# Scores by key in 18 units instead of 20: two diagonal key blocks share a unit and a probability buffer

### What is the reference?

```python
# x: (8, 1024, 256) float32; weights 256x256; FFN hidden size 768, integer weights times 1/127
xn = _layernorm(x, axis=-1)
# attention: b=8, s=1024, h=16 heads, dk=16
Q, K, V = (einsum('bsd,ed->bse', xn, w) for w in (wq, wk, wv))     # split in 16 heads
Q, K = _apply_rope(Q, sin, cos), _apply_rope(K, sin, cos)
scores = einsum('bhqd,bhkd->bhqk', Q, K) / sqrt(dk)
scores = where(tril, scores, -inf)                                  # causal
attn = einsum('bhqk,bhkd->bhqd', softmax(scores), V)
s = einsum('bse,de->bsd', attn, wo)
# feed-forward, of the same xn
g = _silu(einsum('bsh,dh->bsd', silu(gate) * up, wd))
return x + s * g
```

### Which lines change?

`key_steps()` replaces the rule of one key block a step. In each half the first key blocks, up to and with the first of the diagonal, have a step each as before; the second diagonal block (384 queries wide) and the last (128 wide) now form one step of 512 columns, and the third (256 wide) has its own. The exponentials of a group come in 18 units, all of 1024 elements a partition, instead of 20 of 1024, 768 and 512 elements; times V has 10 steps instead of 12, one of which in each half does two key blocks. The columns that TensorE computes and multiplies are the same. The probability buffer of a step is counted over the groups (`(g * NSTEP + s) % 4`). The masks of a group go from 12 to 14, since the two diagonal blocks of the joint unit are masked apart, head by head. ORDER has 36 turns, 18 of each kind and none empty, and all places are new. SHIFT (how many maxima units of the group after next are done early) goes from 8 to 7. In the first phase the constants for the masks and the filling of `ks` change places between two blocks of GpSimd's program; the filling writes 32 bits at a time with the same bit pattern, and the first peeked unit waits for the constants.

```diff
--- before.py
+++ after.py
...
 MAX_UNIT = 2.0 ** 15
+MAX_UNITS = struct.unpack("f", struct.pack("I", 0x78007800))[0]
...
@@ -243,25 +245,9 @@
                 ch(pool.memset(vs[:, :, :, :], 0.0))
                 ch(pool.memset(vs[:, :, :, DK:DK + 1], 1.0))
 
-                def constants():
-                    ch = Chain(pool, s_c)
-
-                    ch(pool.memset(pick[:, :, :], 0.0))
-                    ch(pool.memset(future[:, :, :, :], 0.0))
...
-                    ch(pool.memset(exp_table[:, :], 0.0))
-
+                for g in range(NG):
+                    pool.memset(keep["ks"][g].rearrange("p j s -> p (j s)").bitcast(F32), MAX_UNITS).then_inc(s_ones, 1)
                 inverse_root(pool, (0, 0))
-                constants()
                 low_tokens(pool, (0, 0))
 
...
@@ -525,8 +511,24 @@
             def _(pool):
                 for s in (rot_add, part_lo[1], lo_pool):
                     s.start(pool)
-                for g in range(NG):
-                    pool.memset(keep["ks"][g][:, :, :], MAX_UNIT).then_inc(s_ones, 1)
+                def constants():
+                    ch = Chain(pool, s_c)
+
+                    ch(pool.memset(pick[:, :, :], 0.0))
+                    ch(pool.memset(future[:, :, :, :], 0.0))
+                    for turned, base in ((0, 0), (1, TILE), (1, -TILE)):
...
+
+                constants()
...
@@ -623,6 +625,8 @@
                             pe.wait_ge(t_lo.sem, t_lo.after(nxt(step)))
                         if u:
                             pe.wait_ge(keep["max_dve"].sem, keep["max_dve"].after((0, 0), u))
+                        else:
+                            pe.wait_ge(s_c, 9)
                         queries_by_keys(pe, ps, keep, s_held, (0, 0), u, T0)
 
                 def transposes(step):
@@ -721,15 +725,28 @@
 PEEKED = sum(len(p) for p in PEEKS)
 
 
+def key_steps():
+
+
+    steps = []
+    for c in range(S // CH):
+        d = c * CT
+        for blocks in [[kb] for kb in range(d + 1)] + [[d + 1, d + 3], [d + 2]]:
+            pieces, at = [], 0
+            for kb in blocks:
+                lo = max(kb * P, c * CH)
+                pieces.append((kb, lo, at, (c + 1) * CH - lo))
+                at += pieces[-1][3]
+            steps.append((c, pieces, at))
+    return steps
+
+
 def key_units():
 
     units = []
-    for c in range(S // CH):
-        for kb in range((c + 1) * CT):
-            lo = max(kb * P, c * CH)
-            w = (c + 1) * CH - lo
-            n = min(PAIR, CH // w)
-            units += [(kb, lo, w, tuple(range(j, j + n))) for j in range(0, PAIR, n)]
+    for s, (c, pieces, w) in enumerate(key_steps()):
+        n = CH // w
+        units += [(s, tuple(range(j, j + n))) for j in range(0, PAIR, n)]
     return units
 
 
@@ -807,14 +824,17 @@
     q_parts_d, k_parts_d, v_d, gate_d = scratch
     ident, identh, woT, escale, oscale = (keep[n] for n in ("ident", "identh", "woT", "escale", "oscale"))
     pick, future, exp_table, s_c = keep["pick"], keep["future"], keep["exp_table"], keep["s_c"]
-    MAXU, EXPU = query_units(), key_units()
+    MAXU, EXPU, STEPS = query_units(), key_units(), key_steps()
     NM, NU = len(MAXU), len(EXPU)
-    SHIFT = 8
+    SHIFT = 7
     PROBS = 4
     TILES = 4
-    NSTEP = sum((c + 1) * CT for c in range(S // CH))
-    diag_units = [u for u, (kb, lo, w, hs) in enumerate(EXPU) if lo == kb * P]
-    ND = len(diag_units)
+    NSTEP = len(STEPS)
+    HALF_STEPS = sum(c == 0 for c, pieces, w in STEPS)
+    diagonal = lambda s: [at for kb, lo, at, w in STEPS[s][1] if lo == kb * P]
+    diag_units = [u for u, (s, hs) in enumerate(EXPU) if diagonal(s)]
+    assert NG * NSTEP % PROBS == 0
+    ND = sum(len(diagonal(EXPU[u][0])) for u in diag_units)
     ctx = ExitStack()
     with ctx:
         sb = lambda n, s, d: ctx.enter_context(nc.sbuf_tensor(n, s, d))
@@ -887,7 +907,7 @@
             return 2 * (turn % SLOTS)
 
 
-        ORDER = "EMEMEMEMEMEMEMEMEMEMEEMEEMEEMEMEMEMEM-M"
+        ORDER = "EMEMEEMMEMEMMEMEMEEMEEMEMEMEMEMMEMEM"
         E_TURN, M_TURN = ([t for t, kind in enumerate(ORDER) if kind == k] for k in "EM")
         TURNS = len(ORDER)
         assert TURNS % SLOTS == 0 and len(E_TURN) == NU and len(M_TURN) == NM
@@ -942,29 +962,26 @@
 
                 return 2 * (SLOTS - 1) + i % 2
 
-            def key_step(u):
-                kb, lo, w, hs = EXPU[u]
-                c = lo // CH
-                return (CT if c else 0) + kb if c else kb
-
-            last_of = {}
-            for u in range(NU):
-                last_of[key_step(u)] = u
-
-
-            V_AT = (9, 13, 15, 15, 20, 23, 26, 34, 37, TURNS + 1, TURNS + 3, TURNS + 7)
+            last_of = {s: u for u, (s, hs) in enumerate(EXPU)}
+
+            def probs(step, s):
+
+                return pr[(step[1] * NSTEP + s) % PROBS]
+
+
+            V_AT = (9, 14, 16, 23, 26, 30, 33, TURNS + 1, TURNS + 4, TURNS + 6)
             late = [s for s in range(NSTEP) if V_AT[s] >= TURNS]
-            TAKE1, OUT1, NORM1 = 3, 17, 9
-            TAKE0, OUT0, NORM0 = 8, 23, 10
-            MAXT, NEG, SPLIT_AT = 27, 11, 16
-            HALVE, ADD = (0, 9), (8, 19)
-            TR, EV, WO, MUL = (5, 29), (2, 16), (7, 32), (7, 17)
-
-
-            V_BEFORE, V_LAST = (0, 1, 1), (3, 5, 6, 7, 9, 11, 13, 15, 17, 19, NU, NU)
-            TR_LAST, WO_LAST = (2, 5, 8, 12, 13, 16, 17), (4, 7, 10, 14, 15, 18, 19)
+            TAKE1, OUT1, NORM1 = 3, 17, 8
+            TAKE0, OUT0, NORM0 = 7, 20, 9
+            MAXT, NEG, SPLIT_AT = 27, 12, 12
+            HALVE, ADD = (0, 5), (7, 17)
+            TR, EV, WO, MUL = (7, 29), (4, 16), (11, 35), (5, 17)
+
+
+            V_BEFORE, V_LAST = (0, 1, 1), (3, 5, 7, 10, 11, 12, 14, 16, NU, NU)
+            TR_LAST, WO_LAST = (2, 5, 8, 12, 13, 15, 16), (4, 7, 10, 14, 15, 17, 17)
             OUT1_LAST, OUT0_LAST, TAKE1_LAST, TAKE0_LAST = 4, 9, 2, 8
-            HALVE_LAST, ADD_LAST = (-1, 1, 5, 11, 11, 12, 13), (6, 8, 10, 14, 15, 17, 19)
+            HALVE_LAST, ADD_LAST = (-1, 1, 5, 10, 10, 11, 12), (6, 8, 10, 14, 15, 16, 17)
 
             def step_before(step, s, n):
 
@@ -1051,13 +1068,13 @@
                     pool.tensor_tensor(mp[:, 1], mneg[:, :], mp[:, 0], ALU.subtract).then_inc(mx_parts.sem, 1)
 
                 def mask(step, n):
-                    kb, lo, w, hs = EXPU[diag_units[n]]
-                    s = key_step(diag_units[n])
-                    blk = pr[s % PROBS].rearrange("p (t j) s -> p t j s", t=2)[:, :, hs[0]:hs[-1] + 1, 0:P]
+                    s, hs = EXPU[diag_units[n]]
                     pool.wait_ge(expo.sem, expo.after(step, diag_units[n] + 1))
                     hold(pool, s_held)
-                    pool.affine_select(out=blk, in_=blk, compare_op=ALU.is_ge, fill=0.0, base=0,
-                                       pattern=[[0, 2], [0, len(hs)], [1, P]], channel_multiplier=-1).then_inc(causal.sem, 1)
+                    for at in diagonal(s):
+                        blk = probs(step, s).rearrange("p (t j) s -> p t j s", t=2)[:, :, hs[0]:hs[-1] + 1, at:at + P]
+                        pool.affine_select(out=blk, in_=blk, compare_op=ALU.is_ge, fill=0.0, base=0,
+                                           pattern=[[0, 2], [0, len(hs)], [1, P]], channel_multiplier=-1).then_inc(causal.sem, 1)
 
                 def split_tile(tile):
                     b, t = tile
@@ -1240,19 +1257,19 @@
                 act.load(out_scale, oscale[0:1, 0:1].bitcast(I32))
 
                 def exponentials(step, u):
-                    kb, lo, w, hs = EXPU[u]
-                    s = key_step(u)
+                    s, hs = EXPU[u]
+                    w = STEPS[s][2]
                     prev = step_before(step, s, PROBS)
                     act.wait_ge(pv_pe.sem, pv_pe.after(*prev))
                     act.wait_ge(st_pe.sem, st_pe.after(step, u + 1))
                     slot = score_slot(step, u)
-                    act.activation(pr[s % PROBS].rearrange("p (t j) s -> p t j s", t=2)[:, :, hs[0]:hs[-1] + 1, 0:w],
+                    act.activation(probs(step, s).rearrange("p (t j) s -> p t j s", t=2)[:, :, hs[0]:hs[-1] + 1, 0:w],
                                    ps[:, slot:slot + 2, 0:w * len(hs)].rearrange("p t (j s) -> p t j s", s=w),
                                    ACT.Exp, scale=exp_scale).then_inc(expo.sem, 1)
 
                 def take_output(step, c):
                     act.wait_ge(o_pe.sem, o_pe.after(earlier(step, 1), c + 1))
-                    act.wait_ge(pv_pe.sem, pv_pe.after(step, CT if c == 0 else NSTEP))
+                    act.wait_ge(pv_pe.sem, pv_pe.after(step, HALF_STEPS if c == 0 else NSTEP))
                     act.activation(ot[:, c], ps[:, O0, :], ACT.Copy).then_inc(o_act.sem, 1)
 
                 def take_tile(tile, bank):
@@ -1301,7 +1318,8 @@
                 pe.wait_ge(s_c, 9)
 
                 def keys_by_queries(step, u):
-                    kb, lo, w, hs = EXPU[u]
+                    s, hs = EXPU[u]
```

(45 more changed lines are left out.)

### What does the profiler show before the change?

How to read it: one execution, slowest core, us unless ns; L and a number is a source line. 1 busy time by engine, 2 the same in 40 slices (tenths; PEclk the granted TensorE clock), 3 DMA queues, 4 the chain that set the end, 5 groups by cost and what they waited for, 6 DMA issues and landing times.

```text
span 1305.1 us, 31201 instructions
## 1 busy us (share of the span) xinstructions
PE 1231.2 (94%) x10999; PEld 574.6 (44%) x10999; DVE 1019.6 (78%) x1245; ACT 883.3 (68%) x1154; POOL 606.2 (46%) x870
## 2 busy tenths in 40 slices
PE   4999999999999799999999999999999999999997
PEld 3556656665654333334333333333333333333333
DVE  5666666666668778898888888888888888888843
ACT  3455555555553367777887888788878887888774
POOL 5665565565563122234434444444344444444444
PEclk8999999999999789999999999999999999999999
DMA  6234334334343411223313233243133232331222
GB/s 217 98 113 145 129 111 146 127 109 150 124 137 118 122 41 43 74 54 103 90 42 106 73 85 90 59 115 90 43 109 94 62 91 74 100 90 43 67 66 82
DMA packets 118437, 125.10 MB, mean 96 GB/s; under 512 B 10928, under 2 KB 103600, under 8 KB 118192
## 3 DMA queue, kind: packets, MB, share of 16 engines
q1 hardware_dynamic: 118320, 123.51, 31.5%
HBM read 72.61 MB, written 50.33 MB: 94 GB/s over the span
## 4 chain that ended last, share of the span: by engine, by line
PE 54%; DVE 6%; ACT 3%; issue 2%; DMA 0%; POOL 0%; SPq 0%; ACTq 0%; DVEq 0%; POOLq 0%
PE ps L1336 21%; PE ps L1318 13%; PE ps L777 9%; DVE mxp L801 5%; PE ps L1372 4%; PE ps L1356 3%; ACT pr L1249 3%; PE ps L785 3%; PE ps L1364 1%; PE ps L1343 1%; DVE mneg L1128 1%; DMA qs<-mp 0%; SPq L990 0%; ACT aT L1261 0%; POOL zt L1076 0%
## 5 line engine op out<-in xcount | busy, mean ns | idle before, releaser
L801 DVE TENSOR_REDUCE mxp<-ps 128x2 f32<-128x1024 f32 (+2 forms) x576 | 682.7, 1221 | 71.5 <-PE ps L785 52.2
L1249 ACT ACTIVATE pr<-ps 128x1024 f32<-128x1024 f32 (+2 forms) x640 | 584.0, 938 | 182.8 <-PE ps L1318 175.9
L1059 POOL TENSOR_SCALAR_AFFINE_SELECT pr<-pr 128x256 f32<-128x256 f32 (+1 forms) x384 | 189.6, 494 | 412.5 <-ACT pr L1249 412.4
L1336 PE MATMUL ps<-pr,vt 128*32 128x512 f32 (+3 forms) x3072 | 325.9, 504 | 1.6 <-ACT ot L1256 1.0
L1318 PE MATMUL ps<-qs,ks 50*128 50x512 f16 (+3 forms) x1536 | 237.3, 331 | 16.8 <-DVE mxp L801 14.1
L777 PE MATMUL ps<-ks,qs 48*128 48x512 f16 (+2 forms) x1792 | 228.3, 307 | 23.5 <-ACT pr L1249 11.4
L1318 PEld LDWEIGHTS ps<-qs,ks 50*128 50x128 f16 x1536 | 70.5, 93 | 243.0 <-issue 236.0
L675 PE MATMUL ps<-xTh,wguT 128*128 128x512 f16 x384 | 145.6, 379 | 0.4 <-ACT vs L566 0.3
L675 PE MATMUL ps<-xTl,wguT 128*128 128x512 f16 x384 | 145.5, 379 | 0.0
L777 PEld LDWEIGHTS ps<-ks,qs 48*128 48x128 f16 x1792 | 84.7, 94 | 111.2 <-issue 98.3
L497 DVE SCALAR_TENSOR_TENSOR h<-ps,sg 128x512 f32<-128x512 f32 x96 | 66.0, 688 | 61.8 <-ACT sg L574 47.3
(11 more groups left out here) (113 smaller groups left out, 1345.3 us busy)
## 6 DMA issues: line engine op xcount, KB each, us to landing
v_d<-vs SPq DMA_DIRECT2D x16, 1024.0 KB, 4.9
vt<-v_d SPq DMA_DIRECT2D x32, 512.0 KB, 4.0
xs<-in_L_attn_x SPq DMA_DIRECT2D x16, 512.0 KB, 4.2
q_parts_d<-parts SPq DMA_DIRECT2D x16, 512.0 KB, 2.9
k_parts_d<-parts SPq DMA_DIRECT2D x16, 512.0 KB, 2.9
gate_d<-gs SPq DMA_DIRECT2D x16, 512.0 KB, 3.2
qs<-q_parts_d SPq DMA_DIRECT2D x64, 128.0 KB, 3.2
ks<-k_parts_d SPq DMA_DIRECT2D x64, 128.0 KB, 3.1
```

Of the source, the lines that this page charges most:

```text
L801: dve.tensor_reduce(dst, ps[:, slot:slot + 2, :].rearrange("p t (n s) -> p (t n) s", s=w), axis=AX.X, op=ALU.max).then_inc(keep["max_dve"] ...
L1059: pool.affine_select(out=blk, in_=blk, compare_op=ALU.is_ge, fill=0.0, base=0, pattern=[[0, 2], [0, len(hs)], [1, P]], channel_multiplier= ...
L1249: act.activation(pr[s % PROBS].rearrange("p (t j) s -> p t j s", t=2)[:, :, hs[0]:hs[-1] + 1, 0:w], ps[:, slot:slot + 2, 0:w * len(hs)].re ...
L1336: ins = pe.matmul(ps[VW * j:VW * (j + 1), O0, lo:CH], vt[g % 2][:, kb, j, :], pr[s % PROBS][:, j, 0:CH - lo], start=kb == 0, stop=kb == (c ...
```

### What were the times without the change?

| | |
|---|---|
| median of 3 runs | 1307.23 us (1306.37 to 1308.35) |
| profiled execution, its own time | 1306.91 us |
| its span | 1305.1 us |
| granted TensorE clock, mean | 0.98 |
| PE (TensorE) busy | 1231.2 us, 94% of the span |
| DVE (VectorE) busy | 1019.6 us, 78% |
| ACT (ScalarE) busy | 883.3 us, 68% |
| POOL (GpSimd) busy | 606.2 us, 46% |
| line 801, DVE maxima out of PSUM, x576 | 682.7 us, mean 1221 ns |
| line 1249, ACT exponentials, x640 | 584.0 us, mean 938 ns |
| line 1336, PE times V, x3072 | 325.9 us |
| line 1318, PE keys by queries, x1536 | 237.3 us |
| line 777, PE queries by keys, x1792 | 228.3 us |
| line 1059, POOL causal mask, x384 | 189.6 us, mean 494 ns |

### What was expected?

The prediction took TensorE to bound the kernel; 0.3 to 0.4 us a group less waiting for slots gave 10 to 13 us over 32 groups, with 10 taken as likeliest, so 1297 us, range 1284 to 1311.

### Did it help?

Run time went down by 2.8%.

| | before | after |
|---|---|---|
| median | 1306.8 us | 1270.72 us (1270.01 to 1270.95) |
| ratio | | 0.9724, 95% interval 0.9707 to 0.974 |
| span of the profiled execution | 1305.1 us | 1269.2 us |
| TensorE busy | 1231.2 us (94%) | 1215.1 us (96%) |
| ScalarE busy | 883.3 us | 868.2 us |

A forecast was written before the change was run, and what follows sets the result against it.

The forecast's parts named there:

- what bounds the kernel: From 800 to 1100 us TensorE bounds, busy 289.57 of 300 us; its columns stay, most idle time precedes score units awaiting slots.
- ScalarE's saving: Exponentials, four of 768 and two of 512 elements becoming four of 1024: 0.33 us a group less, off TensorE's path.
- the share of the idle time that goes: TensorE's waits before score units: 0.3 to 0.4 us of 0.91 idle a group go, 10 to 13 us over 32 groups.
- TensorE's busy time as a floor: From 800 to 1100 us, columns stay the same, so only TensorE's 10.4 us of idle time can be gained.
- the moved constants and fills: GpSimd's work at the start of the kernel, counted as no gain or loss.
- The way to the other side: Paired maxima in the new order cost 0.5 us a group against a 0.2 us gain, giving 1317 us; slower had chance 0.20.
- Three pairs of maxima in a row: New order's three places: two maxima take VectorE 2.44 us against about 2.1 for three turns, holding TensorE up to 0.35 each.

### Why was the prediction wrong in its size?

The main cause of the 36 us: TensorE stops less often for a PSUM slot. Of 0.98 us a group (25.99 to 25.01), 0.59 are idle time of TensorE, most of it before score units that waited for a slot, and one turn more at one place of the new order costs 0.7 us, with or without work in it. The three slots of score units are taken again after three turns; the joint units cut the turns of a group from 39 to 36, and the new order spreads the units that are left so that almost every slot has been read when its turn comes. Neither half does it alone:

| units | order | us a group | kernel, us |
|---|---|---|---|
| 20, 39 turns | before | 25.99 | 1306.8 |
| 20, 39 turns | that of the change, the extra units put in | 26.69 | 1323.2 |
| 18 joint, 36 turns | strictly by turns, places of the change | 26.96 | 1330.6 |
| 18 joint, 39 turns, three of them empty | that of the change | 26.41 | 1315.0 |
| 18 joint, 36 turns | that of the change | 25.01 | 1270.7 |

- **Right: what bounds the kernel.** It was said that TensorE bounds, that its columns stay and that the gain comes from its waits for slots. In 300 us the idle times before the 384-, 256- and 512-column score matmuls fell from 3.5, 2.9 and 2.8 us to 0.8, 0.0 and 0.0. That the 2.8 us too were waits for slots is not in the rows: for 0.4 of them alone a releaser is named.
- **Right: ScalarE's saving is off the path.** With the exponentials of the four joint units of a group cut in two, ScalarE was busy 0.34 us a group more, about what the prediction let it save (0.33), and a group took 25.0 us as before; the kernel took 1272.5 us instead of 1270.7.
- **Wrong: the share of the idle time that goes.** The prediction took 0.3 to 0.4 us of the 0.91 that TensorE idles in a group; 0.59 went. The share was a guess; nothing in the rows carried it. It could have been read better, since two waits came back in each of the 11 groups of the stretch. TensorE's waits of the kernel before (us in total, times, longest):

```profile
PE ps L1318 <- DVE mxp L801: 3.5, 11, 0.3
PE ps L777 <- ACT pr L1249: 3.4, 13, 0.4
```

  The first stood before one 384-column unit, for a reduction that VectorE began late as it stood waiting 0.65 us for the transposed maxima. Of the second 2.9 us stood at one 256-column unit, for the exponential of the short 128-column unit three turns earlier. With 20 units in the new order both are gone too, but 4.8 us for a reduction stand at another unit; with the joint units as well nothing comes in their place.
- **Wrong: TensorE's busy time as a floor.** The prediction held that only the 10.4 us of idle time in 300 us were to be had. Busy time per group fell as well, from 25.09 to 24.70 us, with the same columns. The rows of a matmul reach past the start that the next one could have: a group of 512-column score matmuls is shown as 0.39 us and the next starts after 0.22 us where nothing holds it. So a wait under some 0.17 us shows as busy, and of a longer one only the rest shows as idle. The four mask matmuls behind the transposed maxima took 0.58 us from start to start where 0.32 us of idle time was shown, and 0.18 us after the change. On this the Trainium skill, "Perfetto Trace Analysis", section Identifying the Most-Contended Engine, says that the busy share of matmuls is no good measure of how near TensorE is to its limit, because pipelined instructions look smaller in the trace. This trace agrees with the first, as 0.39 us a group of busy time went where it was 96.5% of the stretch. It does not agree with the reason: here the rows look larger than the room that they take, 0.39 us against 0.22, and the measurement decides.
- **Missed: a step of times V that streams shorter.** In the second half's diagonal the three steps of 384, 256 and 128 columns held TensorE for 0.78, 0.57 and 0.36 us from start to start, 1.71 in all; the joint step and the one of 256 take 1.00 and 0.57, 1.57 in all. That is 0.14 us a group of the 0.39; the first half had its 256 and 128 in a row already and gained nothing. This is read from the rows, not tried by itself. Each step and what starts behind it, before:

```profile
820.82 0.85 PE L1336 MATMUL ps<-pr,vt 128*32 128x384 f32 x8
821.60 0.39 PE L1318 MATMUL ps<-qs,ks 50*128 50x512 f16 x2
...
822.26 0.64 PE L1336 MATMUL ps<-pr,vt 128*32 128x256 f32 x8
822.83 0.34 PE L1318 MATMUL ps<-qs,ks 50*128 50x384 f16 x2
...
824.55 0.42 PE L1336 MATMUL ps<-pr,vt 128*32 128x128 f32 x8
824.91 0.83 PE L1372 MATMUL ps<-woT,aT 128*128 128x256 f16 x6
```

  and after, the joint step as one line:

```profile
829.09 1.07 PE L1354 MATMUL ps<-pr,vt 128*32 128x384 f32 x16
830.09 0.39 PE L1337 MATMUL ps<-qs,ks 50*128 50x384 f16 x4
...
830.63 0.64 PE L1354 MATMUL ps<-pr,vt 128*32 128x256 f32 x8
831.20 0.39 PE L794 MATMUL ps<-ks,qs 48*128 48x512 f16 x2
```

- **Missed: the first groups.** The prediction counted every group alike. The first four gave 7.8 us (110.7 to 102.9), where four times 0.98 is 3.9. Busy time, granted clock and DMA of before from 475 us on (columns PE, PEld, DVE, ACT, POOL, clock, DMA):

```profile
475.00:490.00 15.00, 13.44 (x129) 4.51 (x128) 13.04 (x13) 9.16 (x12) 5.71 (x12) 0.89 0.35 89
...
520.00:535.00 15.00, 13.70 (x118) 4.34 (x118) 11.92 (x15) 10.36 (x13) 3.60 (x8) 0.89 0.07 19
```

and after:

```profile
475.00:490.00 15.00, 13.68 (x154) 5.02 (x146) 13.75 (x14) 11.21 (x13) 4.53 (x10) 1.00 0.36 89
...
520.00:535.00 15.00, 13.67 (x142) 4.59 (x138) 13.91 (x14) 10.93 (x12) 6.75 (x16) 1.00 0.41 99
```

  The clock is the mean of a stretch; 1.00 is 2.4 GHz and 0.5 would be 1.2 GHz. Before, it fell back to 1.2 GHz for a part of each of the second to fourth group, which took 26.8 to 27.0 us where the fifth, at 1.00, took 25.2. After, it stayed at 1.00 from 475 to 1250 us. Before, TensorE was busy 13.4 to 14.0 us of each 15 in these stretches, after 13.7 to 14.2. What keeps the clock up was not tried. The first group gave another 1.7 us (30.1 to 28.4), but it is no firm number: with the exponentials cut in two it took 30.6 us and the rest of the groups what they take after the change.
- **Right: nothing for the moved constants and fills.** Up to the first transposition of maxima the kernel after took 442.4 us and the one before 443.1. The four kernels made from the one after took 441.3 to 443.5 us up to there, the two made from the one before 443.7 and 444.8, so this 0.6 us lies within what such kernels differ by.
- **The way to the other side did not come.** Three pairs of maxima in a row were feared, since two take 2.44 us on VectorE against 2.1 us for three turns. The sum was a little off: 26.1 us by 36 turns makes 2.2 us for three, so a pair could hold TensorE for 0.27 us rather than 0.35, and that way would have ended at about 1314 us rather than 1317. From 520 to 1230 us TensorE waited 1.5 us in all for a reduction. The fear was not idle, though: order and slots can cost more than the change gained. With the joint units strictly by turns the kernel took 1330.6 us, with three stops a group for slots.

Left open: how the 1.68 us between 20 and 18 units in the new order divide. One turn makes 0.7 us of it, as an empty turn at the same place costs the same, and the shorter step of times V 0.14 us; the rest is turns or work. The three empty turns gave 1.40 us back, but two of them stood in a row with nothing to fill the place. Open as well is whether 20 units with an order and places fitted to them, or 18 strictly by turns with places fitted to that, would come near.

### What carries over to other kernels?

Where several engines share a ring of a few PSUM slots, count the turns, not only the work: a short unit holds a slot as a long one does, and an empty turn that moved no instruction still cost (three of them 1.4 us in a group of 25.0). Measure room on TensorE from start to start against the shortest spacing of the same matmul, as idle time shows only part of a wait. Change order, places and units together: here a part of the change without the rest was slower than the kernel before by 17 us (order and places alone), 24 us (all but the order) and 109 us (the joint units with the old places, a part of it by a lower clock).

The Trainium skill, "Perfetto Trace Analysis", section Optimization Strategy, reads the same gap repeated through a stretch as a sign that on-chip memory for the next tile may be short; this case's trace agrees: the repeated gaps, 22 and 11 in 11 groups with the joint units strictly by turns, were all waits for one of three PSUM slots.

### What did the runs show of the hardware?

Times V in float32 takes a fixed part beside its columns: from start to start eight matmuls of 128, 256, 384 and 512 columns took 0.36, 0.57, 0.78 and 1.00 us, so about 0.21 us for 128 columns and 0.14 us fixed. Two steps in a row pay the fixed part once: 256 and 128 columns took 0.79 us in a row and 0.93 apart, and the joint 384 and 128 took 1.00. The score matmuls of the same blocks did not show it: a half's two units of 384 columns and its one of 128 held TensorE for 0.17, 0.17 and 0.12 us, its two joint units for 0.22 us each.

A slot passes on fast: in 24 of 26 groups of the kernel with three empty turns, the first score matmuls that took a slot started 0.10 us after the end of the reduction that had read it.
